# Output stage of a transformer layer: x in six buffers, the partial sum kept in yt, x added later

**Profile.** How to read it: one execution, slowest core, us unless ns; L and a number is a source line. 1 busy time by engine, 2 the same in 40 slices (tenths; PEclk the granted TensorE clock), 3 DMA queues, 4 the chain that set the end, 5 groups by cost and what they waited for, 6 DMA issues and landing times.

```text
span 1482.7 us, 20891 instructions; the slowest of 8 cores (1471.8 to 1482.7 us)
## 1 busy us (share of the span) xinstructions
PE 1297.9 (88%) x7126; PEld 533.2 (36%) x7126; DVE 515.5 (35%) x615; ACT 647.5 (44%) x1172; POOL 331.5 (22%) x349
## 2 busy tenths in 40 slices
PE   2889999889998999999998875564999999999998
PEld 1444444333332333333332332221444444444443
DVE  4454545744443444354533442224012102102101
ACT  1555666467665676766655432223310310310310
POOL 7355350032222322232321021112111101001000
PEclk9999999899999999999999997765999999999999
DMA  9799999075787776679773452222954203204203
GB/s 195 127 128 146 139 135 124 9 194 159 196 160 195 184 209 187 185 201 216 170 199 121 171 184 86 85 85 71 226 128 129 86 29 123 76 29 128 71 29 100
DMA packets 59208, 200.82 MB, mean 135 GB/s; under 512 B 7178, under 2 KB 9282, under 8 KB 55140
## 3 DMA queue, kind: packets, MB, share of 16 engines
q0 software_dynamic: 34448, 119.03, 40.1%
q1 hardware_dynamic: 24276, 80.44, 16.1%
q10 hardware_dynamic: 384, 0.02, 0.0%
HBM read 196.30 MB, written 70.27 MB: 180 GB/s over the span
## 4 chain that ended last, share of the span: by engine, by line
PE 71%; DVE 8%; issue 7%; DMA 6%; ACT 4%; POOL 3%; ACTq 0%; DVEq 0%; SPq 0%; POOLq 0%
PE ps L954 15%; PE ps L972 15%; PE ps L822 11%; PE ps L792 6%; PE ps L771 6%; PE ps L726 6%; PE ps L797 4%; DMA xo<-x 3%; PE ps L779 3%; DVE yd L1486 2%; POOL xo L619 2%; PE ps L720 2%; PE psh L819 1%; DVE xo L1561 1%; DMA xt<-x 1%
## 5 line engine op out<-in xcount | busy, mean ns | idle before, releaser
L1084 ACT ACTIVATE pt<-ps,fb 128x512 bf16<-128x512 f32 (+3 forms) x640 | 360.1, 621 | 193.4 <-PE ps L779 104.7
L822 PE MATMUL ps<-wm,xgt 128*128 128x512 bf16 x736 | 212.5, 391 | 23.3 <-DVE og L1502 19.4
L954 PE MATMUL ps<-yn,w1r 128*128 128x512 bf16 x1024 | 223.7, 381 | 0.0
L972 PE MATMUL ps<-w2r,h 128*128 128x512 bf16 x1024 | 221.7, 379 | 0.0
L1137 ACT ACTIVATE h<-ps 128x512 bf16<-128x512 f32 x128 | 76.4, 597 | 312.2 <-PE ps L954 312.2
L954 PEld LDWEIGHTS ps<-yn,w1r 128*128 128x128 bf16 x1024 | 100.4, 98 | 122.3 <-issue 3.2
L972 PEld LDWEIGHTS ps<-w2r,h 128*128 128x128 bf16 x1024 | 100.2, 98 | 120.8
L1502 DVE COPY og<-ps 128x512 f32<-128x512 f32 x92 | 62.1, 676 | 233.4 <-PE ps L822 233.2
L792 PE MATMUL ps<-pt,vtl 128*64 128x512 bf16 (+3 forms) x640 | 122.2, 378 | 14.6 <-DVE yd L1486 13.5
L1580 DVE SCALAR_TENSOR_TENSOR ro<-gr,wk,ro 128x1024 f32<-128x1024 f32 x32 | 41.1, 1285 | 239.6 <-DMA gr<-ygscr,gix 140.1
L771 PE MATMUL ps<-q,k 64*128 64x512 bf16 (+3 forms) x640 | 117.7, 364 | 6.0 <-DVE vtl L1197 3.4
(11 more groups left out here) (195 smaller groups left out, 1312.3 us busy)
## 6 DMA issues: line engine op xcount, KB each, us to landing
ygscr<-og SPq DMA_DIRECT2D x46, 512.0 KB
wescr<-ew POOLq DMA_DIRECT2D x64, 256.0 KB, 29.2
xt<-x SPq DMA_DIRECT2D x16, 512.0 KB, 15.8
xo<-x SPq DMA_DIRECT2D x16, 512.0 KB, 4.3
accscr<-xo SPq DMA_DIRECT2D x16, 512.0 KB, 2.9
ro<-accscr SPq DMA_DIRECT2D x16, 512.0 KB, 3.3
out<-ro SPq DMA_DIRECT2D x16, 512.0 KB, 3.3
xnscr<-xr SPq DMA_DIRECT2D x16, 256.0 KB, 12.6
```

Of the source, the lines that this page charges most:

```text
L822: m = e.matmul(pb[6 + i % 2][:, 0:512], XGT[s % 2][:, k * 128:(k + 1) * 128], Wm[s // 2 % 2][:, k * D + hf * 512:k * D + (hf + 1) * 512], ...
L954: i = e.matmul(pb[j % 4][:, 0:512], W1R[k][:, j * 128:(j + 1) * 128], YN16[:, k * T + b * 512:k * T + (b + 1) * 512], start=(k == 0), stop ...
L972: i = e.matmul(pb[4 + (u % 2) * 2 + hf][:, 0:512], H16[hk][:, o * 128:(o + 1) * 128], W2R[hk // 4][:, hk % 4 * D + hf * 512:hk % 4 * D + ( ...
L1084: e.activation(Pt[u % 6][:, q0:512], pb[2 * (n % 2) + j][:, q0:512], AF.Exp, bias=fb[:, h:h + 1]).then_inc(act_exp, 1)
```

**Old kernel.**

| what | value |
|---|---|
| time, median of 3 runs | 1487.53 us (1485.49 to 1488.04) |
| the profiled execution's own time | 1484.32 us |
| its span, slowest core | 1482.7 us (cores: 1471.8 to 1482.7) |
| busy: TensorE, ScalarE, VectorE, GpSimd | 88%, 44%, 35%, 22% |
| mean rate of the DMA engines | 135 GB/s |
| output stage, first to last projection chain | 852.0 to 1032.6 us |
| feed forward | 1032.6 us to the end |

**Computes.**

```python
def layer(x, ...):                       # x: (8, 2048, 1024) float32
    xn = layernorm(x)                    # eps 1e-5, no weights
    return x + attn(xn) + moe(xn)

def attn(x):
    xs = rms_norm(x, ln1_w)              # 16 heads of 64
    q, k, v = normalize(xs @ Wq), normalize(xs @ Wk), xs @ Wv
    p = softmax(causal(q @ k.T + rel_bias[bucket]) * scale)
    y = (p @ v) @ Wo + x
    z = rms_norm(y, ln2_w)
    return relu(z @ W1) @ W2 + y         # W1: (1024, 4096), W2: (4096, 1024)

def moe(x):                              # top 2 of 8 true and 2 null experts
    weights, selected = top_k(softmax(x @ gate_w.T), 2)
    return sum_k(norm_w[k] * (x @ expert_w[sel_k] + expert_b[sel_k]))
```

**Modification.** x gets six buffers instead of four; the two new ones lie where W2's fourth tile comes later. Tiles 4 and 5 are loaded once the attention has ended, tile t + 6 as soon as ScalarE has read tile t. yt gets four buffers. VectorE adds the experts' biases to yt in place, after the scaled copy for the feed forward has been made, and SyncE stores yt; GpSimd adds nothing. The scratch thus lacks x, and in the feed forward SyncE loads x into gr, VectorE adds it, and both gathers come after that, through the same gr. The late W1 tiles are issued one per token tile, and three of the four W2 tiles of SyncE inside the stage.

```diff
@@ -302,8 +302,8 @@
 
     WoR = at("wo_r", (128, 8 * D), BF16, 64 * KB)
     xnb = [at(f"xnb{i}", (128, D), F32, (160 + 4 * i) * KB) for i in range(2)]
-    xo = [at(f"xo{i}", (128, D), F32, (168 + 4 * i) * KB) for i in range(4)]
-    yt = [at(f"yt{i}", (128, D), F32, (184 + 4 * i) * KB) for i in range(2)]
+    xo = [at(f"xo{i}", (128, D), F32, (168, 172, 176, 180, 56, 60)[i] * KB) for i in range(6)]
+    yt = [at(f"yt{i}", (128, D), F32, (184, 188, 152, 156)[i] * KB) for i in range(4)]
     y16 = [at(f"y16_{i}", (128, D), BF16, (192 + 2 * i) * KB) for i in range(2)]
     junk = at("junk", (128, D), BF16, 200 * KB)
     YN16 = at("yn16", (128, 8 * T), BF16, 0)
@@ -336,7 +336,8 @@
     st_yg = [sem(f"st_yg{i}") for i in range(2)]
     ld_wo = sem("ld_wo")
     ld_ln2 = sem("ld_ln2")
-    ld_xo = [sem(f"ld_xo{i}") for i in range(4)]
+    ld_xo = [sem(f"ld_xo{i}") for i in range(6)]
+    ld_gx = sem("ld_gx")
     st_r = [sem(f"st_r{i}") for i in range(4)]
     ld_gr = sem("ld_gr")
     ld_w1, ld_w1b = sem("ld_w1"), sem("ld_w1b")
@@ -365,7 +366,7 @@
 
     pe_wo, act_xn, dve_yt, dve_cb = sem("pe_wo"), sem("act_xn"), sem("dve_yt"), sem("dve_cb")
     act_ss, act_r2, dve_yn, pe_yt = sem("act_ss"), sem("act_r2"), sem("dve_yn"), sem("pe_yt")
-    act_ev, pool_r = sem("act_ev"), sem("pool_r")
+    act_ev = sem("act_ev")
     pe_h, act_h, pe_o, dve_o = sem("pe_h"), sem("act_h"), sem("pe_o"), sem("dve_o")
     NCONST = 7
 
@@ -421,8 +422,8 @@
                             ).then_inc(st_yg[s % 2], 16)
 
         def xo_load(t):
-            e.dma_start(xo[t % 4][:, :], x_d[t * 128:(t + 1) * 128, :]
-                        ).then_inc(ld_xo[t % 4], 16)
+            e.dma_start(xo[t % 6][:, :], x_d[t * 128:(t + 1) * 128, :]
+                        ).then_inc(ld_xo[t % 6], 16)
 
         for i in range(NPC):
             yg_store(i)
@@ -431,27 +432,29 @@
                 for t in range(4):
                     xo_load(t)
 
+        e.wait_ge(pe_pv, NST)
+        xo_load(4)
+        xo_load(5)
+
+        def w2_load(i):
+            e.dma_start(W2R[i][:, :], w2_d[i, :, :]).then_inc(ld_w2[i], 16)
+
+
         e.wait_ge(cv_1, 256)
         e.wait_ge(cv_2, 256)
-        e.wait_ge(pe_qk, NST)
         e.wait_ge(pool_y, 40)
-        for i in range(4):
-            k = W1_LATE[i]
-            e.dma_start(W1R[k][:, :], w1_d[i, :, :]).then_inc(ld_w1b, 16)
-
-        def w2_load(i):
-            e.dma_start(W2R[i][:, :], w2_d[i, :, :]).then_inc(ld_w2[i], 16)
-
-
         for t in range(NTT):
-            e.wait_ge(pool_r, t + 1)
-            e.dma_start(acc_d[t * 128:(t + 1) * 128, :], xo[t % 4][:, :]
+            if t < 4:
+                e.dma_start(W1R[W1_LATE[t]][:, :], w1_d[t, :, :]).then_inc(ld_w1b, 16)
+            if t + 6 < NTT:
+                e.wait_ge(act_xn, t + 1)
+                xo_load(t + 6)
+            elif t < 13:
+                w2_load(t - 10)
+            e.wait_ge(dve_xb, t + 1)
+            e.dma_start(acc_d[t * 128:(t + 1) * 128, :], yt[t % 4][:, :]
                         ).then_inc(st_r[t % 4], 16)
-            if 2 <= t and t + 2 < NTT:
-                e.wait_ge(st_r[(t + 2) % 4], 16 * ((t + 2) // 4))
-                xo_load(t + 2)
-        for i in range(4):
-            w2_load(i)
+        w2_load(3)
 
         e.wait_ge(dve_yn, NTT)
         e.wait_ge(pe_yt, NTT)
@@ -467,6 +470,9 @@
                     e.wait_ge(st_out[u % 2], 16 * (u // 2))
                 e.dma_start(ro[u % 2][:, :], acc_d[u * 128:(u + 1) * 128, :]
                             ).then_inc(ld_ro[u % 2], 16)
+                if u >= 1:
+                    e.wait_ge(dve_cb, 3 * u)
+                e.dma_start(gr[:, :], x_d[u * 128:(u + 1) * 128, :]).then_inc(ld_gx, 16)
         e.wait_ge(st_out[0], 16 * (NTT // 2))
         e.wait_ge(st_out[1], 16 * (NTT // 2))
 
@@ -613,23 +619,19 @@
             done += 1
         y_mul(e, 31)
 
-        for t in range(NTT):
-            e.wait_ge(dve_yt, t + 1)
-            e.wait_ge(dve_xb, t + 1)
-            e.tensor_tensor(xo[t % 4][:, :], xo[t % 4][:, :], yt[t % 2][:, :], ALU.add
-                            ).then_inc(pool_r, 1)
-
         e.wait_ge(pe_b, NTT)
-        for i in range(4, 8):
+        for i in (4, 6, 7):
             w2_load(i)
+        e.wait_ge(st_r[2], 64)
+        e.wait_ge(st_r[3], 64)
+        w2_load(5)
 
         e.wait_ge(st_z, 16)
         e.wait_ge(st_yg[0], 16 * ((NSL + 1) // 2))
         e.wait_ge(st_yg[1], 16 * (NSL // 2))
         e.wait_ge(act_ss, NTT)
         for i in range(2 * NTT):
-            if i:
-                e.wait_ge(dve_cb, i)
+            e.wait_ge(dve_cb, 3 * (i // 2) + 1 + i % 2)
             e.indirect_dma_start(gr[:, :], None, yg_d[:, :],
                                  bass.IndirectOffsetOnAxis(ap=gix[i % 2][:, i // 2:i // 2 + 1],
                                                            axis=0)).then_inc(ld_gr, 16)
@@ -1086,10 +1088,10 @@
 
 
         def y_xn(t):
-            e.wait_ge(ld_xo[t % 4], 16 * (t // 4 + 1))
+            e.wait_ge(ld_xo[t % 6], 16 * (t // 6 + 1))
             if t >= 2:
                 e.wait_ge(dve_yt, t - 1)
-            e.activation(xnb[t % 2][:, :], xo[t % 4][:, :], AF.Identity,
+            e.activation(xnb[t % 2][:, :], xo[t % 6][:, :], AF.Identity,
                          bias=nmr[:, t:t + 1], scale=rstd[:, t:t + 1]).then_inc(act_xn, 1)
 
         def y_norm(t):
@@ -1097,7 +1099,7 @@
             e.wait_ge(dve_yt, t + 1)
             if t >= 2:
                 e.wait_ge(dve_yn, t - 1)
-            e.activation(junk[:, :], yt[p][:, :], AF.Square, accum_out=r2c[:, p:p + 1]
+            e.activation(junk[:, :], yt[t % 4][:, :], AF.Square, accum_out=r2c[:, p:p + 1]
                          ).then_inc(act_ss, 1)
             e.wait_ge(act_ss, t + 1)
             e.activation(r2c[:, 2 + p:3 + p], r2c[:, p:p + 1], AF.Ln,
@@ -1129,11 +1131,10 @@
                 e.wait_ge(pe_o, 4 * b)
             if b == 0 and j == 0:
                 e.wait_ge(dve_yt, NTT - 1)
-            if b == 0 and j == 8:
-                for k in range(4):
-                    e.wait_ge(st_r[k], 64)
             if b == 0 and j == 24:
                 e.wait_ge(dve_yn, NTT)
+                e.wait_ge(st_r[0], 64)
+                e.wait_ge(st_r[1], 64)
             e.activation(H16[j][:, :], pb[j % 4][:, 0:512], AF.Relu).then_inc(act_h, 1)
             if n in (1, 4):
                 y_ev(NTT - 2 + n // 4)
@@ -1536,14 +1537,12 @@
             p = t % 2
             e.wait_ge(pe_wo, t + 1)
             e.wait_ge(act_xn, t + 1)
-            if t >= 2:
-                e.wait_ge(pool_r, t - 1)
-                e.wait_ge(act_ss, t - 1)
-                e.wait_ge(dve_yn, t - 1)
+            if t >= 4:
+                e.wait_ge(st_r[t % 4], 16 * (t // 4))
             if t == 1:
                 e.wait_ge(st_yg[0], 16 * ((NSL + 1) // 2))
                 e.wait_ge(st_yg[1], 16 * (NSL // 2))
-            e.tensor_tensor(yt[p][:, :], ps[:, p * 1024:(p + 1) * 1024],
+            e.tensor_tensor(yt[t % 4][:, :], ps[:, p * 1024:(p + 1) * 1024],
                             xnb[p][:, :], ALU.add).then_inc(dve_yt, 1)
 
         def y_norm(t):
@@ -1551,14 +1550,14 @@
             e.wait_ge(act_r2, 2 * (t + 1))
             if t >= 2:
                 e.wait_ge(pe_yt, t - 1)
-            e.scalar_tensor_tensor(y16[p][:, :], yt[p][:, :], r2c[:, 2 + p:3 + p],
+            e.scalar_tensor_tensor(y16[p][:, :], yt[t % 4][:, :], r2c[:, 2 + p:3 + p],
                                    ln2r[:, :], ALU.mult, ALU.mult).then_inc(dve_yn, 1)
 
         def y_biases(t):
             e.wait_ge(pe_b, t + 1)
-            e.wait_ge(act_xn, t + 1)
-            e.wait_ge(ld_xo[t % 4], 16 * (t // 4 + 1))
-            e.tensor_tensor(xo[t % 4][:, :], ps[:, 2048:3072], xo[t % 4][:, :], ALU.add
+            e.wait_ge(act_ss, t + 1)
+            e.wait_ge(dve_yn, t + 1)
+            e.tensor_tensor(yt[t % 4][:, :], ps[:, 2048:3072], yt[t % 4][:, :], ALU.add
                             ).then_inc(dve_xb, 1)
 
         e.wait_ge(ld_ln2, 16)
@@ -1573,10 +1572,11 @@
         def o_experts(u):
             r = ro[u % 2][:, :]
             e.wait_ge(ld_ro[u % 2], 16 * (u // 2 + 1))
+            e.wait_ge(ld_gx, 16 * (u + 1))
+            e.tensor_tensor(r, gr[:, :], r, ALU.add).then_inc(dve_cb, 1)
             for k in range(2):
                 e.wait_ge(ld_gr, 16 * (2 * u + k + 1))
-                if k:
-                    e.wait_ge(dve_cb, 2 * u + 1)
+                e.wait_ge(dve_cb, 3 * u + 1 + k)
                 e.scalar_tensor_tensor(r, gr[:, :], wk[k][:, u:u + 1], r,
                                        ALU.mult, ALU.add).then_inc(dve_cb, 1)
 
@@ -1584,7 +1584,7 @@
         o_experts(1)
         for u in range(NTT):
             e.wait_ge(pe_o, u + 1)
-            e.wait_ge(dve_cb, 2 * u + 2)
+            e.wait_ge(dve_cb, 3 * u + 3)
             e.tensor_tensor(ro[u % 2][:, :],
                             ps[:, (2 + u % 2) * 1024:(3 + u % 2) * 1024],
```

**Estimate beforehand.** The prediction took a ring through the buffer of x, and no engine, to bound the output stage. From 1487.5 us it took 96 for the stage, added 9 for the end and 2 for a first-block wait: 1402 us, range 1384 to 1424.

**Outcome.** New time over old: 0.9367, so faster.

The kernel takes 1394.06 us after the change (median of four executions; 1391.37 us the lowest), against 1487.78 us before: ratio 0.9367, 95% interval 0.9348 to 0.9385. All medians here are of all executions, while the ratios leave out those in which a die ran at a lower clock (one after the change). The ratios of the experiments are to executions of the kernel before that were taken beside them (median 1485.92 us). The profiled execution took 1394.56 us with a span of 1393.0 us; its slowest core is core 6, where that of before was core 3, so the lengths of stages are compared and not times since the start.

The account below looks back on a forecast made before the run.

Parts of the forecast that it names:

- Where the gain comes from: Output stage: earlier fetches of x cut the loop behind VectorE's 8.9 us waits; stage 180.5 to 84 us, gain 96.
- TensorE's 4.5 us a tile as the new limit: Output stage: 3.46 us projection, 0.45 transposes and 0.55 biases remain per tile, about 4.5 us; sixteen tiles make 72 us.
- 12 us of stage for DMA traffic: Output stage: 12 us added to 72 because about 20 MB must pass in that time; 66 us at 306 GB/s, 84 at 240.
- 9 us for a longer end of the kernel: Feed forward's end: last two tiles' chains each grow 8.5 us, moving the end from 1477.4 to near 1485.5, about 9 us.
- the second load: Feed forward, each tile's chain: the second load through the one buffer gr adds about 2 us.
- 2 us of waiting in the first block of the feed forward: Feed forward, first block: a wait there was put at 2 us.
- The strongest opposite: Output stage: DMA and halved clock hold 11.5 us a tile, kernel about 1495 us; chance of any slower result 0.02.

**Why the prediction was right, and which of its terms were not.**

The main cause: before the change, each token tile of the output stage fetched x behind the store of an earlier tile's sum, and load, normalisation, adds, sum and store made a ring of 12.9 us, in which even TensorE was busy for only 55% of the time (19.4 of 35 us from 905 to 940 us), at a granted clock of 0.70. The change fetches x six tiles ahead, into a buffer that ScalarE has read and that never holds a sum. The output stage (first projection matmul to first W1 matmul) fell from 180.6 to 81.4 us and the kernel from 1487.8 to 1394.1 us.

- **Where the gain comes from: right.** The prediction read the ring from VectorE's 8.9 us waits for the normalised x, and said that fetching x earlier would cut it. With the earlier loads alone, and GpSimd adding as before, the kernel took 1405.7 us (ratio 0.945) and the stage 100.1 us. With the sum taken off GpSimd and the rest of the change in place, but the loads behind the stores, it took 1470.8 us (0.988), stage 159.5 us. The two parts are worth 80.5 and 21.1 us of stage each by itself, and 99.2 together. What the rest of the change adds to the earlier loads is about what it gives alone, 100.1 - 81.4 = 18.7 us: GpSimd's sum was a link in the old ring, 12.9 us a turn with it and 10.9 without, and with the earlier loads it held the tile at 6.3 us, where without it TensorE's own 4.54 us are left. The Trainium skill ("GPSIMD Engine Reference", section "Elementwise — side-by-side cycle accounting") has the float32 add of GpSimd take 1.96 times as long as VectorE's, for 2048 elements. Here it is 2342 ns against 1218 ns for 128x1024, 1.92 times, which agrees. What the move is worth is not read from that ratio but from the place of the sum in the ring.
- **TensorE's 4.5 us a tile as the new limit: right.** The trace shows 4.54 us (3.56 + 0.45 + 0.53), with VectorE waiting 0.8 us for TensorE in an ordinary tile. The clock, which stood near 0.70 in the old ring, was 1.00 in the stage except for one stretch of 10 us.
- **12 us of stage for DMA traffic: right that it costs something, too large, and by another path.** The prediction set about 20 MB against a mean rate. The stage moved 21.6 MB at 267 GB/s on the core shown, but what it paid for was one burst: 81.4 - 16 x 4.54 leaves 8.8 us, and most of them are two waits of VectorE, 2.0 and 4.7 us, the second for a store of 512 KB that took 14.8 us to land and held one of four buffers. The DMA engines were full just there, at 334 to 346 GB/s. The size depends on the core: the stage took 75.7 to 81.4 us on the eight, so that 12 us came near is in part luck. The Trainium skill ("DMA: Bandwidth & Descriptors", section "Where 436 GB/s comes from") gives about 358 GB/s as a core's share of HBM. The 346 GB/s of the fullest 10 us, with eight cores running, lie below it, but for 2 us inside them (875.25 to 877.27 us) the trace has 432 GB/s, so short stretches aren't held to it. With the weights' loads spread out and partly moved behind the stage, no store was late and the stage took 74.8 us on every core.
- **9 us for a longer end of the kernel: right in kind, 7.3 us measured.** The tail, from VectorE's add of token tile 12 with the product of W2 to the end of the last such add, took 50.0 us against 42.7 before. Without the load and the add of x in the feed forward it was 42.7 us again, and the kernel took 1385.0 us. The chains of the last two tiles grew by 15.3 us together (from 32.4 to 47.7 us between the adds of tiles 12 and 14), where the prediction had 17. The term that was mis-sized is the second load: put at 2 us, it cost 2.5 us in one chain (8.73 us from the add to the first data, against 6.24 before) and nothing in the other (7.75 against 8.26), where the sum's own load had been waited for as long.
- **2 us of waiting in the first block of the feed forward: wrong for this kernel.** From the first W1 matmul to the add of token tile 12 the kernel took 403.5 us, as before (403.6), and in its first block TensorE waited for no experts' rows on any of the eight cores. The chain that could have stopped it there was ready 2.8 us early, with three W2 tiles already loaded in the stage. With those loads moved behind the stage and the late W1 tiles spread out it came late, and TensorE waited 4.6 us and then ran slowly for one token tile.

The sum was 1402 us, 8 us too high: 3.2 us from the stage (a gain of 99.2 against 96), 1.7 from the tail and 2 from the first block. The rest, about 1 us, is no term of the sum: the traced stage begins later, by 3.1 us, and the medians differ by 4 us more than the spans of the two traces. The strongest opposite was a stage held at 11.5 us a tile by DMA and the halved clock. It did not come. With the loads put back behind the stores a tile did take 11.2 us at a clock of 0.70, but there the DMA engines were busy for 0.34 of the time: the order of the loads held it, not their amount.

**What to carry to other kernels.**

A stage in which no engine is near full and one wait comes back in each turn is a ring: write down its links with their times, and cut it where data that depends on nothing (here x, an input) is made to wait for a buffer that holds a result. A result that is summed into the buffer of an input ties the input's next load to the result's store; put the sum elsewhere. Work that is put off to the end of the kernel costs what its chain exceeds the slack by (here 15.3 us of longer chains made 7.3 us of tail), and a pause that is taken out of one stage can come back in the next, if the transfers that caused it are only moved there.

**What the runs showed that was not expected.**

- **The pause moved with the loads.** With the late W1 tiles spread over the stage and three W2 tiles moved behind it, the stage of the slowest core was 6.5 us shorter and the feed forward up to token tile 12 was 7.2 us longer, of which 4.6 us are one wait of TensorE and 2.7 us the slower matmuls after it. In that run the first load of x in the feed forward took 27.45 us; at the end of the kernel, with little else under way, such a load takes about 5 us (4.50 us in the last tile after the change). Both sets of loads were moved together, so which of them brings which of the two effects is read from the traces and not shown by a run of its own.
- **A pause costs more than its length.** After that wait of 4.6 us the next 64 matmuls took 16.54 us, 258 ns each, where 216 ns is usual. In the output stage after the change the granted clock was 0.66 in the 10 us behind the late store, and 1.00 on both sides.
- **An add in place is a new wait.** Writing the biases into yt makes that add wait for the copy that reads yt. In the ring with the old loads the add starts 1.39 us after the copy does, against 1.20 us before the change; after the change that costs nothing, where TensorE sets the pace.
- **The pause differs by core.** After the change the output stage took 75.7 us on one core and 81.4 us on another, with the same program and the same loads; with the weights' loads spread out it took 74.8 us on all eight. The core with the longest stage was the slowest of its trace, so it set the time.
